# Modulation matmuls regrouped, look-ahead heads in turns, and the start of a two-layer kernel reordered

## The diff under test

The modulation takes the silu of `c` as the stationary operand, repeated four times to 32 columns, and streams the weights past it into four groups of 32 PSUM partitions, each with a quarter of the part's outputs. ScalarE copies the result out, a new step `turn_c` transposes it, and VectorE picks the columns. The gate rows are read from the same copy. GpSimd's clears of two buffers wait for the first silu. ScalarE's clears become steps of their own. The look-ahead loops over tiles outside and heads inside. The head's list is reordered, and the numbers of identity transposes are changed.

```diff
 HEAD = """
-    0stats:0 0silu:0 1stats:0 0wqkv_load:0 0mod_load:0 0x0:0 0norm:0 1norm:0 0spare:0 0cols:0 0setup:0 1x0:0 0mod_load:1
-    0w0_load:0 0spare:1 0cols:1 0feat:0 0rows:0 1feat:0 0kq:0 1mod_load:0 0kq:1 1mod_load:1 0v:0 0bias0:0 0setup0:0
+    0silu:0 0stats:0 0wqkv_load:0 0clear:0 0mod_load:0 0x0:0 0spare:0 0cols:0 0spare:1 0turn_c:0 0norm:0 1x0:0 0spare:2
+    0feat:0 0clear:1 1stats:0 0w0_load:0 0mod_load:1 0setup:0 0spare:3 0kq:0 1norm:0 0kq:1 1mod_load:0 0cols:1 1feat:0
+    0turn_c:1 0v:0 0setup0:0 0sc0:0 0sc0:1 0rows:0 0wt0:0 0wt0:1 1mod_load:1 0bias0:0 0ga0_load:0 1silu:0 1kq:0
...
-SPARE = (16, 4, 9, 13, 15, 10, 7, 5, 25, 10)
+SPARE = (17, 3, 5, 8, 13, 13, 15, 10, 7, 4, 5, 25, 10)
+QUARTERS = [slice(32 * q, 32 * q + 32) for q in range(4)]
+WIDE = [(hi - lo) * P // 4 for lo, hi in COLS]
...
-            for j in range(*COLS[n]):
-                for kk in range(KC):
-                    mm = te.matmul(banks[i][:, j * B:(j + 1) * B], w[:, kk, j * P:(j + 1) * P], sil[:, kk, :],
-                                   start=(kk == 0), stop=(kk == KC - 1))
-            mm.then_inc(full[i], 1)
-
-        elif step == "rows":
...
-                    mm = te.matmul(banks[i][0:B, 0:D], sil[:, kk, :], w[:, kk, j * P:j * P + D], start=(kk == 0),
-                                   stop=(kk == KC - 1))
...
+            for kk in range(KC):
+                for q, rows in enumerate(QUARTERS):
+                    col = COLS[n][0] * P + q * WIDE[n]
+                    mm = te.matmul(banks[i][rows, 0:WIDE[n]], sil[:, kk, :, :].rearrange("p r b -> p (r b)"),
+                                   w[:, kk, col:col + WIDE[n]], start=(kk == 0), stop=(kk == KC - 1))
+            mm.then_inc(full[i], 1)
+
+        elif step == "turn_c":
...
+            for t in range(n + 1):
+                mm = te.transpose(banks[i][:, t * P:(t + 1) * P], k.mod[b].raw[n][:, t * P:(t + 1) * P], c_.ident[:, :])
+            mm.then_inc(full[i], 1)
...
-            for h, rows in enumerate(HALVES):
-                i, nth = at[step, b, n, h]
-                te.wait_ge(drained[i], nth - 1)
-                for j in tiles:
-                    w = (j + 1) * P
+            for j in tiles:
+                w = (j + 1) * P
+                for h, rows in enumerate(HALVES):
+                    i, nth = at[step, b, n, h]
+                    if j == tiles[0]:
+                        te.wait_ge(drained[i], nth - 1)
                     mm = te.matmul(banks[i][:, TILE_AT[j]:TILE_AT[j] + w],
                                    b1.ku[rows, j * P:(j + 1) * P], b1.qu[rows, 0:w], start=True, stop=True)
-                mm.then_inc(full[i], 1)
+                    if j == tiles[-1]:
+                        mm.then_inc(full[i], 1)
...
+        elif step == "cols":
+            i, nth = at[step, b, n, 0]
+            a.wait_ge(full[i], nth)
+            a.copy(k.mod[b].raw[n][:, :], banks[i][:, 0:WIDE[n]]).then_inc(drained[i], 1)
...
+    g.wait_ge(s["mod_sil"], 1)
     g.memset(k.first[0].v[:, :, :, :], 0.0)
     g.memset(k.first[0].k[:, :, :, :, :], 0.0).then_inc(s["setup_pool"], 1)
...
         elif step == "w1_load":
-            i, nth = at["rows", 1, 0, 1]
-            sp.wait_ge(full[i], nth)
+            for which in range(2):
+                for part in range(2):
+                    i, nth = at["cols", which, part, 0]
+                    sp.wait_ge(full[i], nth)
```

More of the change, by code:

```diff
@@ L52 @@
 HEAD = """
-    0stats:0 0silu:0 1stats:0 0wqkv_load:0 0mod_load:0 0x0:0 0norm:0 1norm:0 0spare:0 0cols:0 0setup:0 1x0:0 0mod_load:1
-    0w0_load:0 0spare:1 0cols:1 0feat:0 0rows:0 1feat:0 0kq:0 1mod_load:0 0kq:1 1mod_load:1 0v:0 0bias0:0 0setup0:0
-    0ga0_load:0 1silu:0 0sc0:0 0sc0:1 0wt0:0 0wt0:1 1kq:0 1ga0_load:0 1kq:1 0tp0:0 0sc0:2 0sc0:3 0wt0:2 0wt0:3 0tp0:1
-    0v:1 1sc0:0 1cols:0 0w1_load:0 1sc0:1 1wt0:0 0tp0:2 0tp0:3 0sc0:4 0pv0:0 0sc0:5 1sc0:2 1tp0:0 0wt0:4 0pv0:1 0wt0:5
-    1v:0 1wt0:1 0sc0:6 0tp0:4 0sc0:7 0tp0:5 0wt0:6 0wt0:7 1v:1 1tp0:1 1sc0:3 1wt0:2 0pv0:2 1wt0:3 0tp0:6 0tp0:7 1sc0:4
@@ new lines @@
+    0feat:0 0clear:1 1stats:0 0w0_load:0 0mod_load:1 0setup:0 0spare:3 0kq:0 1norm:0 0kq:1 1mod_load:0 0cols:1 1feat:0
+    0turn_c:1 0v:0 0setup0:0 0sc0:0 0sc0:1 0rows:0 0wt0:0 0wt0:1 1mod_load:1 0bias0:0 0ga0_load:0 1silu:0 1kq:0
+    1ga0_load:0 1kq:1 0tp0:0 0sc0:2 0sc0:3 0wt0:2 0wt0:3 0tp0:1 0v:1 1sc0:0 1cols:0 0w1_load:0 1sc0:1 1wt0:0 0tp0:2
+    0tp0:3 1turn_c:0 0sc0:4 0pv0:0 0sc0:5 1sc0:2 1tp0:0 0wt0:4 0pv0:1 0wt0:5 1v:0 1wt0:1 0sc0:6 0tp0:4 0sc0:7 0tp0:5
+    0wt0:6 0wt0:7 1v:1 1tp0:1 1sc0:3 1wt0:2 0pv0:2 1wt0:3 0tp0:6 0tp0:7 1sc0:4 1sc0:5 1tp0:2 1tp0:3 1pv0:0 1wt0:4 1wt0:5
@@ new lines @@
+    0pv0:3 1sc0:6 1sc0:7 1wt0:6 1tp0:4 1pv0:1 1wt0:7 1tp0:5 0out0:0 0out0:1 0stats:1 1tp0:6 1tp0:7 1bias0:0 1pv0:2
+    0norm:1 1cols:1 1pv0:3 0spare:4 0feat:1 1out0:0 0cn1:0 1turn_c:1 1out0:1 0gc:0 0cn2:0 0twist:0 0gc:1 1stats:1 0cn3:0
+    1norm:1 0gc:2 0cn4:0 1feat:1 0spare:5 1gc:0 0cn1:1 0spare:6 0cn2:1 0spare:7 0cn3:1 0spare:8 0cn4:1 0cn1:2 1cn1:0
+    1rows:0 0cn2:2 1gc:1 0spare:9 0cn3:2 1gc:2 0cn4:2 1cn2:0 0gate0:0 1twist:0 0fin0:0 0stats:2 1cn3:0 0norm:2 0spare:10
+    1cn4:0 2x0:0 2stats:0 0spare:11 0feat:2 0spare:12 0proj:0.0 1cn1:1 0proj:0.1 0vc:0 1cn2:1 2norm:0 0vc:1 1cn3:1
@@ new lines @@
+    2ga0_load:0 0look:0.0 0look:0.1 1cn4:1 0vc:2 2feat:0 1cn1:2 0proj:0.2 2bias0:0 2kq:0 0tables:0 2kq:1 1cn2:2
+    0turn_vu:0 0proj:0.3 2sc0:0 2sc0:1 2wt0:0 2v:0 2wt0:1 1cn3:2 0look:0.2 0term:0 0proj:1.3 2tp0:0 2tp0:1 2sc0:2 2sc0:3
+    2wt0:2 2v:1 2wt0:3 1cn4:2 2sc0:4 1gate0:0 0proj:1.0 0proj:0.4 2sc0:5 2tp0:2 2wt0:4 2tp0:3 2wt0:5 0proj:1.2 0proj:1.1
+    2pv0:0 0w:0.0 0w:0.1 2pv0:1 2tp0:4 2sc0:6 2sc0:7 2wt0:6 2tp0:5 2wt0:7 0turn_vu:1 0su:0 0su:1 0sw:0 0sw:1 2pv0:2
+    0look:1.0 0sc:0 0vc:3 2tp0:6 2tp0:7 1fin0:0 0su:2 0sw:2 0weigh:0 0look:1.1 0look:1.2 0term:1 0w:1.0 2pv0:3 0sc:1
@@ new lines @@
+    0sc:2 0turn:0 2out0:0 2out0:1 0proj:1.4 0weigh:1 0su:3 2stats:1 2norm:1 0su:4 0proj:2.2 0attend:0 0sw:3 0sw:4
+    2feat:1 0proj:2.3 0sc:3 0turn:1 0weigh:2 2cn1:0 1stats:2 1norm:2 2twist:0 2cn2:0 2gc:0 0attend:1 2gc:1 0w:1.1 2cn3:0
+    0turn:2 2gc:2 2cn4:0 0proj:2.1 0proj:2.0 0turn_vu:2 2cn1:1 0attend:2 0look:2.0 0look:2.1 2cn2:1 0o_out:0 0weigh:3
+    0su:5 2cn3:1 0sw:5 0look:2.2 0term:2 0sc:4 0sc:5 0turn:3 0w:2.0 2cn4:1 0weigh:4 2cn1:2 0proj:3.1 0weigh:5 0proj:3.2
+    0proj:3.0 0proj:2.4 2cn2:2 0w:2.1 0attend:3 2cn3:2 0turn:4 2cn4:2 0su:6 0su:7 2gate0:0 0attend:4 0sw:6 0sw:7
@@ L77 @@
+    0proj:3.3 0turn:5 0turn_vu:3 0look:3.0 0sc:6 0sc:7 2fin0:0 0su:8 0attend:5 0o_out:1 0weigh:6 2stats:2 0sw:8
+    0look:3.1 0term:3 0proj:3.4 0turn:6 0look:3.2 0weigh:7 0sc:8 0w:3.0 0w:3.1 0attend:6 0weigh:8 0su:9 2norm:2 0sw:9
+    0turn:7 0su:10 0sw:10 0sc:9 0attend:7 0turn:8 0sc:10 0su:11 0attend:8 0o_out:2 0weigh:9 0weigh:10 0sw:11 1feat:2
+    0turn:9 2feat:2 0sc:11 0attend:9 0turn:10
 """
@@ L245 @@
             "out1": 1, "feat_t": KC, "gate": 1, "probs": 1, "pos": 1, "index": 1, "turn_x": 1, "hidden": 1,
-            "output": 1, "cols": 1}
+            "output": 1, "cols": 1, "turn_c": 1}
 def products(step, b, n):
-    if step == "rows":
-        return len(ROWS[b])
     if step == "cn1":
@@ L314, with __init__ @@
 class Modulation:
-    def __init__(self, keep, sb, layer, w):
+    def __init__(self, keep, sb, layer, w, rsize):
         n = f"m{layer}"
-        self.w = w
+        self.w, self.rsize = w, rsize
         self.cols = keep(n + "cols", [P, B, NMOD])
@@ L320, in __init__ @@
         self.th = sb(n + "th", [P, KC, B])
-        self.sil = sb(n + "sil", [P, KC, B])
+        self.sil = sb(n + "sil", [P, KC, 4, B])
         self.size = sb(n + "size", [P, B, NMOD])
-        self.rows = sb(n + "rows", [B, len(ROWS[layer]) * D])
-        self.rsize = sb(n + "rsize", [B, len(ROWS[layer]) * D])
+        self.raw = [sb(f"{n}raw{part}", [P, WIDE[part]]) for part in range(2)]
+        self.rows = sb(n + "rows", [P, WIDE[1]])
 class Block0:
@@ L513, in __init__ @@
         setup = Arena(nc, b1.setup_at, b1.attention_at)
-        self.mod = [Modulation(keep, setup, layer, self.b1.wqkv[:, :, layer * 6 * D:(layer + 1) * 6 * D])
+        rsize = setup("mrsize", [P, WIDE[1]])
+        self.mod = [Modulation(keep, setup, layer, self.b1.wqkv[:, :, layer * 6 * D:(layer + 1) * 6 * D], rsize)
                     for layer in range(2)]
@@ L545, in tensor_engine @@
             te.wait_ge(drained[i], nth - 1)
-            for j in range(*COLS[n]):
-                for kk in range(KC):
-                    mm = te.matmul(banks[i][:, j * B:(j + 1) * B], w[:, kk, j * P:(j + 1) * P], sil[:, kk, :],
-                                   start=(kk == 0), stop=(kk == KC - 1))
-            mm.then_inc(full[i], 1)
-        elif step == "rows":
-            w, sil = k.mod[b].w, k.mod[b].sil
-            for r, j in enumerate(ROWS[b]):
-                i, nth = at[step, b, n, r]
-                te.wait_ge(drained[i], nth - 1)
-                for kk in range(KC):
```

(50 more changed lines are left out.)

## The program it belongs to

```python
mod = (silu(c) @ wmod).reshape(8, 6, 1, -1)          # c 8x256, wmod 256x1536, once for each layer
sa, ca, ga, sb, cb, gb = (mod[:, i] for i in range(6))
ga = (2 * (ga >= 0) - 1) * maximum(abs(ga), 0.25)    # gb likewise
h = layernorm(x) * (1 + ca) + sa
x = x + ga * attention(h)
h = layernorm(x) * (1 + cb) + sb
x = x + gb * feed_forward(h)
...
# in the attention of layer 1, 8 heads of 64:
term1 = where(causal_mask, 0, (qc / 8) @ vu.T)
lookahead = where(causal_mask, sigmoid((qu / 8) @ ku.T), 0)
scores = (qc / 8) @ kc.T - silu(term1 @ lookahead.T)
```

## Baseline

| | before |
|---|---|
| median of 3 runs | 1936.11 us |
| profiled execution, its own time | 1935.96 us |
| its span | 1934.6 us |
| TensorE matmul busy | 1918.7 us (99%), 11306 records |
| TensorE weight loads | 1329.8 us (69%) |
| VectorE, ScalarE, GpSimd | 1093.6, 919.1, 693.4 us |
| TensorE in the chain that ended last | 97% |
| mean granted clock | 0.996 |

### Its profile

One profiled execution on the slowest core, in us unless ns is written; L12 is line 12 of the kernel. 1 busy time (PEld: TensorE's weight loads), 2 busy tenths in 40 slices (PEclk: granted clock), 3 DMA queues, 4 the chain that ended last, 5 costly groups with the idle time before them and its releaser, 6 DMA issues.

```text
span 1934.6 us, 30539 instructions
## 1 busy us (share of the span) xinstructions
PE 1918.7 (99%) x11306; PEld 1329.8 (69%) x11306; DVE 1093.6 (57%) x2904; ACT 919.1 (48%) x1970; POOL 693.4 (36%) x769
## 2 busy tenths in 40 slices
PE   8999999999999999999999999999999999999998
PEld 6855655765675576557656655665786888888887
DVE  5777575658566655755675655577534447223221
ACT  5646665566556555655555566354334321111111
POOL 3303334234332433342343324343434333333332
PEclk9999999999999999999999999999999999999999
DMA  4020000000000100010010000050120223233333
GB/s 130 1 101 1 12 12 28 21 3 13 27 23 1 40 1 23 10 30 23 1 39 2 23 1 15 23 178 1 35 81 6 68 65 102 60 78 80 83 77 70
DMA packets 59697, 76.79 MB, mean 40 GB/s; under 512 B 7120, under 2 KB 52824, under 8 KB 59296
## 3 DMA queue, kind: packets, MB, share of 16 engines
q1 hardware_dynamic: 46448, 57.28, 8.9%
q0 software_dynamic: 12288, 16.79, 5.0%
q10 hardware_dynamic: 816, 0.79, 0.1%
HBM read 53.71 MB, written 21.00 MB: 39 GB/s over the span
## 4 chain that ended last, share of the span: by engine, by line
PE 97%; DVE 1%; ACT 1%; DMA 0%; issue 0%; POOL 0%; SPq 0%; ACTq 0%; DVEq 0%; POOLq 0%
PE bank L772 15%; PE bank L989 12%; PE bank L1002 11%; PE bank L839 7%; PE bank L894 4%; PE bank L863 4%; PE bank L875 4%; PE bank L788 3%; PE bank L757 3%; PE bank L598 3%; PE bank L907 3%; PE bank L624 3%; PE bank L848 3%; PE bank L825 2%; PE bank L719 2%; PE bank L650 2%
## 5 line engine op out<-in xcount | busy, mean ns | idle before, releaser
L1239 ACT ACTIVATE h<-bank 128x512 f32<-128x512 f32 x128 | 76.3, 597 | 363.8 <-PE bank L989 363.7
L989 PE MATMUL bank<-xin,ew 128*128 128x256 f32 x1024 | 234.3, 381 | 0.0
L1002 PE MATMUL bank<-ew,h 128*128 128x256 f32 x1024 | 226.7, 379 | 0.0
L1783 POOL TENSOR_TENSOR s<-s,ri 128x256 f32<-128x256 f32 (+3 forms) x128 | 160.1, 1269 | 158.0 <-DVE ri L1538 158.0
L1002 PEld LDWEIGHTS bank<-ew,h 128*128 128x128 f32 x1024 | 194.2, 190 | 27.7 <-issue 1.5
L989 PEld LDWEIGHTS bank<-xin,ew 128*128 128x128 f32 x1024 | 189.5, 190 | 23.4 <-issue 0.2
L1821 POOL DMA_INDIRECT out<-y,indices x64 | 102.6, 1604 | 267.6 <-DVE y L1675 168.5
L1215 ACT ACTIVATE s<-s,mn 128x128 f32<-128x128 f32 (+3 forms) x256 | 141.0, 552 | 109.1 <-DVE mn L1531 108.9
L1516 DVE SCALAR_TENSOR_TENSOR th<-th,bank 128x384 f32<-128x384 f32 (+1 forms) x192 | 104.2, 593 | 112.1 <-ACT th L1206 112.1
L1675 DVE SCALAR_TENSOR_TENSOR y<-bank,gates,gbe 128x256 f32<-128x256 f32 x64 | 30.9, 483 | 238.8 <-PE bank L1002 236.1
L839 PE MATMUL bank<-look,term 128*128 128x384 f32 (+3 forms) x512 | 153.3, 439 | 0.0
(11 more groups left out here) (322 smaller groups left out, 3663.6 us busy)
## 6 DMA issues: line engine op xcount, KB each, us to landing
ew<-L_ffn_w SPq DMA_DIRECT2D x24, 1024.0 KB, 8.2
x1s<-x_scratch SPq DMA_DIRECT2D x8, 512.0 KB, 5.6
out<-x1s SPq DMA_DIRECT2D x8, 512.0 KB, 2.9
xn_scratch<-n_xn SPq DMA_DIRECT2D x8, 512.0 KB, 2.9
x<-L_attn_x SPq DMA_DIRECT2D x7, 512.0 KB, 3.9
x_scratch<-x SPq DMA_DIRECT2D x7, 512.0 KB, 2.9
wqkv<-w_qkv SPq DMA_DIRECT2D x1, 3072.0 KB, 10.1
wqkv<-L_wmod SPq DMA_DIRECT2D x2, 1024.0 KB, 8.2
```

The source lines that it names most:

```text
L989: mm = te.matmul(banks[i][:, g * 2 * P:(g + 1) * 2 * P], w1[:, kk, (2 * n + g) * P:(2 * n + g + 1) * P], xin[:, kk, :, :].rearrange("p h s ...
L1002: mm = te.matmul(banks[i][:, 0:D], ex.h1[:, g, n * P:(n + 1) * P], w2[:, g, :], start=(g == 0), stop=(g == FC - 1))
L1783: done = g.tensor_tensor(sc, sc, b1.ri[u % 2][:, m, :].unsqueeze(2).to_broadcast([P, 2, w]), ALU.mult)
```

## Timing with the edit

Change in run time: -0.34%.

| | after | before |
|---|---|---|
| median | 1929.57 us (1926.57 to 1930.45, 8 runs) | 1935.76 us (1933.52 to 1936.59, 8 runs) |
| ratio to before | 0.9966, 95% interval 0.9957 to 0.9976 | |
| profiled execution, its own time and span | 1930.44, 1928.9 us | 1935.96, 1934.6 us |

What follows compares the result with a forecast made beforehand. The prediction took TensorE, busy 99% of the span, as the bound, so removed matmul time counts almost fully. Gains of 7, 4.5 and 10 us sum to 21.5: 1936.1 becomes about 1914.6 us, between 1906 and 1926.

Steps and rivals of the forecast that it cites:

- the start: First layer's start: batch 0's projections near 14.5 us instead of 24.49, about 3 us given back; gain 7 us.
- layer 1's modulation: Second layer's modulation: weights streamed in overlapping column groups, 2.5 to 3 us with transposes; gain 4.5 us.
- the look-ahead: Heads in turns: unit 0 from 1.18 to 0.83 us; 11 us over 32 units, 10 counted.
- The way to the other side: Late wide weights stall TensorE about 10 us, head pairs overlap no better: about 1940 us; slower by over 0.2%: 0.02.

## Looking back

### Why the prediction was wrong

**The outcome.** I forecast 21.5 us from three places: 7 from the start, 4.5 from layer 1's modulation, 10 from the look-ahead. The change brought 6.2 us, from 1935.8 to 1929.6, and nearly all of it comes from how the first layer's modulation is computed at the start of the kernel, with the silu as stationary operand and the weights streamed through four column groups. Its wide part took TensorE 6.87 us ahead of batch 0's transposes before, and 1.94 in the same place in the new form (both nearly twice what such groups took later at full clock, 3.74 and 1.07). With the old order of the steps and only the new form of these matmuls the kernel took 1927.6 us (ratio 0.9962, 0.9950 to 0.9975), as fast as the whole change; with the new order and the old matmuls it took 1932.7 us.

**Right in size, half right in cause: the start is worth 7 us.** I expected batch 0's projections near 14.5 us and 3 us given back behind them. They start at 14.51 instead of 24.49 us, and batch 1's projections, the next large step, start at 29.98 instead of 36.09: 6.1 us. That TensorE sets the time there held. But I put the late start down only to VectorE, which served the second batch's statistics first, and looked for the gain in the order of the steps. With VectorE's order left as it was and nothing moved, the new form alone starts the projections at 18.35 us with nothing left to do behind, and batch 1's at 30.03. The new order starts them earlier but puts nearly as much behind them: 3.9 of its 9.98 us are given back by batch 1's projections, where I had counted 3.

**Wrong: "Over 32 units that is 11 us, of which I count 10."** This is the step that failed most, and it accounts for two thirds of the miss. I divided the busy time of each shape by its count, 123 ns for the look-ahead's 128-wide records and 173 for the 256-wide ones, and took the sum of 1.18 us as the time of the first unit. Busy time of a group is the union of its own records; where records of two shapes overlap, both groups count the overlap. In the timeline the first two units, 12 records, took 1.58 us, while the group figures give 2.09 (four records each at 123, 173 and 227 ns, the last for the 384-wide ones, 10.9 us by 48). The heads, on partitions 0 to 63 and 64 to 127, already ran in pairs: two records of 0.37 us filled 0.39 us together. With the heads in turns the same 12 records take 1.57 us, all 512 of the kernel 82.9 instead of 84.4, so that 1.6 us of matmul time stand in place of the 11. At most 0.5 of them showed in the lead over the kernel before at 1480 us, and they were lost again in waits at 1494 to 1496. With only the loops put back the kernel took 1928.8 us, the same as the whole change within the spread.

**Wrong: "Gain 4.5 us" for layer 1's modulation.** That the new matmuls overlap was right, and their size too, about 2.4 us with their transposes: the wide part went from 4.75 to 1.07 us (1.0 of this is the clock, since the old group takes 3.74 at full clock), the narrow one from 1.85 to 0.64, and the rows, 1.89 us, are gone. The step that failed is to count this time in full because TensorE is busy 99% of the span. The wide part stood beside a chain of VectorE, GpSimd and VectorE, the second normalisation of batch 0, whose last tile was ready 7.2 us after its input both before and after (82.33 to 89.54 us, then 76.38 to 83.59). Before, identity transposes and matmuls at half clock filled the time; after, TensorE sat idle for 2.6 us in it, and the granted clock fell from 2.4 to 1.2 GHz for 3.4 us behind it. The stretch took 14.97 us before and 15.20 after, and from batch 1's projections to the first layer 1 projection the lead over the kernel before did not grow: 6.11 us, then 6.17. When GpSimd's bias addition was held back so that it no longer ran beside that normalisation, the normalisation took 1.38 us instead of 3.88, the stretch 11.02, and the kernel 1924.3 us; when the idle time was filled with 20 more identity transposes, these cost nothing, the clock stayed up, and the kernel took 1926.4 us.

Where the rows of layer 1 had stood, TensorE now waits 1.29 us for ScalarE, so that their 1.89 us brought 0.5. The narrow part's 1.2 us came back around 45 us, half of them as waits for GpSimd and ScalarE (0.38 and 0.18 us).

**The way to the other side did not happen.** The late load of the wide weights did not stall TensorE: the wide matmuls start at 22.49 us, where the projections end (14.51 plus 8.05).

### What to carry to other kernels

Don't add the busy times of groups by shape where records of different shapes overlap: read several instances in the timeline, and look whether the pairs you want to create are there already. Where identity transposes or other filler stand ahead of a step, TensorE may not be what sets that stretch, however busy it looks; find the chain of the other engines that does, before you count shorter matmuls as gain. A matmul with a handful of moving columns and a full stationary operand is worth turning round: here 32 records of 8 columns took 3.74 us at full clock, and 16 records of 256 columns in four column groups, for the same outputs, 1.07.

### What the runs showed of the hardware

Four column groups overlap almost fully. 16 records of 256 columns took 1.07 us, 67 ns each by the union, where eight records of 256 columns over the whole array took 1.89 us, 236 ns each.

Two matmuls on different halves of the rows ran side by side although the kernel issued both tiles of one head before those of the other. The Trainium skill, TensorE: Matmul & The Clock Gate, section "The mechanism" of Part 3, states that matmuls start and end strictly in program order and that weight loads are pulled ahead. The trace of before does not follow the order in which the kernel issues them: a second 128-wide record starts within 0.02 us of the first, ahead of any 256-wide one, and the two heads' last 256-wide records start 0.01 us apart. No run shows what arranges them so, or whether it happens before the matmuls reach TensorE.

A VectorE instruction of 128x256, 0.41 us when alone (four in 1.38, since their records overlap), took 2.50 us beside one GpSimd addition of 2.34 us.

The granted clock fell to half in the kernel before too, from 84.6 to 91.4 us, 2.5 us into the 32 records of 8 moving columns, with TensorE busy throughout (6.80 of 6.80 us):

```profile
84.60:91.40 6.80, 6.80 (x40) 0.50 0.00 0
```

Near 1119 us it fell for 3.4 us with TensorE busy throughout too (8.80 of 8.80 us from 1110.0 to 1118.8); 16 records of 8 moving columns had run from 1116.18 to 1118.11. In three of the seven profiled executions it did not fall there. In these three the lead over the kernel before grew by 1.6 us within a few us, which is what the half clock cost there.

In the kernel after it fell during the idle time and stayed down for 3.4 us:

```profile
84.80:88.20 3.40, 3.40 (x9) 0.50 0.94 357
```

(Columns: stretch, its length, TensorE busy and records, granted clock, DMA share, GB/s.) At the start the same instructions met half clock for 6.8 us in the profiled run of the whole change and for 3.4 us in that with the loops put back; batch 0's projections took 8.05 us in the one and 7.43 in the other. Together with the half clock near 1119 us it may be part of why runs of one kernel here differ by 2 to 4 us, which no run isolated.
